# Ten weight slots and five row slots in place of eight and four, weight pairs two steps earlier, in a two-layer graph kernel on one core

**Trace summary.** One profiled execution on the slowest core, in us unless ns is written; L12 is line 12 of the kernel. 1 busy time (PEld: TensorE's weight loads), 2 busy tenths in 40 slices (PEclk: granted clock), 3 DMA queues, 4 the chain that ended last, 5 costly groups with the idle time before them and its releaser, 6 DMA issues.

```text
span 577.8 us, 5251 instructions
## 1 busy us (share of the span) xinstructions
PE 561.4 (97%) x1798; PEld 331.6 (57%) x1798; DVE 491.1 (85%) x542; ACT 507.7 (88%) x464; POOL 82.9 (14%) x74
## 2 busy tenths in 40 slices
PE   9999999999899999999999999999999999889976
PEld 8888888456555655565556555655555565444434
DVE  6777768999879989998999899989998999499742
ACT  5788878799649999989998999899989998999975
POOL 2889999000000000000000000000000000000000
PEclk9999999999899999999999999999999999979999
DMA  5980000689788888888788978887888884435002
GB/s 183 416 353 19 21 0 0 253 339 361 302 304 313 321 295 309 297 325 305 287 319 322 334 276 331 326 300 297 309 314 311 304 301 146 150 145 214 18 36 91
DMA packets 23129, 142.24 MB, mean 246 GB/s; under 512 B 2720, under 2 KB 3136, under 8 KB 6720
## 3 DMA queue, kind: packets, MB, share of 16 engines
q1 hardware_dynamic: 22960, 141.66, 65.3%
q10 hardware_dynamic: 144, 0.26, 0.1%
HBM read 139.81 MB, written 2.10 MB: 246 GB/s over the span
## 4 chain that ended last, share of the span: by engine, by line
PE 78%; ACT 11%; DVE 6%; issue 3%; DMA 2%; SPq 0%; POOL 0%; DVEq 0%; ACTq 0%; POOLq 0%
PE l_ps L444 29%; PE acc_ps L411 12%; PE hw_ps L374 5%; PE hw_ps L380 5%; PE hw_ps L377 5%; PE acc_ps L400 5%; PE acc_ps L402 5%; PE acc_ps L401 5%; ACT wt_pair L565 3%; ACT wt_pair L570 3%; ACT wt_pair L582 3%; DVE wt_pair L721 2%; DMA row_in<-adjT_dram 2%; PE var_ps L428 1%; PE acc_ps L352 1%
## 5 line engine op out<-in xcount | busy, mean ns | idle before, releaser
L444 PE MATMUL l_ps<-wt_pair,msg 128*128 128x512 f32 x504 | 228.1, 597 | 0.0
L444 PEld LDWEIGHTS l_ps<-wt_pair,msg 128*128 128x128 f32 x504 | 96.2, 192 | 111.8 <-issue 110.1
L715 DVE SCALAR_TENSOR_TENSOR wt_pair<-wt_pair 128x2048 f32<-128x2048 f32 x64 | 146.1, 2283 | 0.0
L565 ACT ACTIVATE wt_pair<-wt_pair 128x4096 f32<-128x4096 f32 (+1 forms) x39 | 116.9, 2997 | 8.7 <-DVE wt_pair L715 8.7
L570 ACT ACTIVATE wt_pair<-wt_pair 128x4096 f32<-128x4096 f32 (+1 forms) x39 | 117.3, 3008 | 1.2
L411 PE MATMUL acc_ps<-row_in,x 128*128 128x512 f32 x208 | 93.2, 592 | 0.0
L582 ACT ACTIVATE wt_pair<-wt_pair 128x4096 f32<-128x4096 f32 (+1 forms) x21 | 62.3, 2968 | 31.6 <-DVE wt_pair L721 31.6
L552 ACT ACTIVATE prods<-hw_ps,node 128x128 f32<-128x128 f32 x256 | 73.2, 374 | 17.1 <-PE hw_ps L380 15.6
L708 DVE TENSOR_TENSOR adj_lo<-row_in,adj_hi 128x2048 fp32r<-128x2048 f32 x38 | 87.1, 2292 | 1.3
L721 DVE SCALAR_TENSOR_TENSOR wt_pair<-wt_pair 128x4096 f32<-128x4096 f32 (+1 forms) x21 | 75.7, 3603 | 3.1 <-ACT wt_pair L570 3.1
L675 DVE SCALAR_TENSOR_TENSOR part_acc<-hw_ps,node,part_acc 128x128 f32<-128x128 f32 x224 | 60.7, 343 | 19.3 <-PE hw_ps L380 19.3
(11 more groups left out here) (74 smaller groups left out, 423.7 us busy)
## 6 DMA issues: line engine op xcount, KB each, us to landing
row_in<-adjT_dram SPq DMA_DIRECT2D x64, 1024.0 KB, 6.9
wt_pair<-adjT_dram SPq DMA_DIRECT2D x64, 1024.0 KB, 4.8
x_in<-xT_dram SPq DMA_DIRECT2D x8, 256.0 KB, 3.9
x_row<-xT_dram SPq DMA_DIRECT2D x8, 256.0 KB, 5.9
outT_dram<-sumT SPq DMA_DIRECT2D x7, 256.0 KB, 2.0
W_in<-W_dram SPq DMA_DIRECT2D x3, 256.0 KB, 4.2
W_in<-W_dram ACTq DMA_DIRECT2D x1, 256.0 KB, 3.7
B_sb<-B_dram SPq DMA_DIRECT2D x1, 256.0 KB, 4.1
```

Source lines behind the costliest of these rows:

```text
L444: mm = pe.matmul(l1_ps[:, t % L1_BANKS, :], msg[:, c % 2, k, :], wt[t % WT_RING][:, k, :], start=(k == 0), stop=(k == CH - 1))
L565: act.activation(w, w, ACT.Ln, bias=TINY).then_inc(ln_made, 1)
L715: dve.scalar_tensor_tensor(out=w, in0=w, scalar=1.0, in1=w, op0=ALU.is_lt, op1=ALU.mult).then_inc(mask_made, 1)
```

**Old kernel.**

| | before |
|---|---|
| median of 3 runs | 579.78 us (579.68 to 581.64) |
| profiled execution, its own time | 579.95 us |
| its span in the profile | 577.8 us |
| PE busy | 561.4 us (97%) |
| ACT busy | 507.7 us (88%) |
| DVE busy | 491.1 us (85%) |
| DMA queue q1 | 141.66 MB, 65.3% of 16 engines |
| chain that ended last | PE 78%, ACT 11%, DVE 6%, issue 3%, DMA 2% |

**Reference program.**

```python
# layer 0
node = h @ W1                                   # 4096 x 16
hw   = einsum('nc,kcf->nkf', h, W2)             # 16 products of 128 x 128
x0   = einsum('nk,nkf->nf', node, hw)
x1   = layernorm(x + relu(adj @ x0 + node @ b))
# layer 1
msg     = x1 @ W + B
sens    = exp(-(1/adj - 1)**2 / (2 * 0.5**2))
weights = where(adj < 1.0, sens, 0)
out     = layernorm(x1 + weights @ msg)
```

**Modification.** The weight ring has ten slots, of which four (before two) lie in the memory of the first stage and are loaded at steps 2, 4, 7 and 9. The row ring has five slots. A low part is written over its own row tile, so that the two separate low buffers go, and a row slot is always loaded again after its matmuls. The layer-0 constants move into the memory of the first stage, `x_row` has one buffer, and `B` is kept once and broadcast. The pairs of weight tiles are made two steps sooner, the squares of a pair that VectorE took are now ScalarE's and the other way round, and the last four tiles go alone, not the last eight. Row 1 splits tiles 1, 3, 5 and 7, and no longer tile 4. The messages of the last row are copied one step later.

```diff
-ROW_RING = 4
-WT_RING = 8
-LATE_SLOTS = 2
+ROW_RING = 5
+WT_RING = 10
+LATE_SLOTS = 4
...
-SPLIT_FIRST = (3, 5, 7)
+SPLIT_FIRST = ((3, 5, 7), (1, 3, 5, 7))
...
-LAST_MASKS = (63, 64, 65, 66, 67, 69, 70, 71)
-LAST_STEPS = (64, 65, 66, 67, 68, 70, 71, 72)
-LAST_SQUARES = (65, 67, 68, 70, 71, 73, 74, 75)
-LAST_WEIGHTS = (65, 66, 67, 68, 70, 71, 72, 73)
+LAST_MASKS = (65, 66, 67, 68)
+LAST_STEPS = (66, 67, 68, 69)
+LAST_SQUARES = (67, 68, 69, 70)
+LAST_WEIGHTS = (67, 68, 69, 70)
 LAST_PAIR = 64 - len(LAST_STEPS)
-LATE_AT = (6, 10)
+LATE_AT = (2, 4, 7, 9)
...
     def is_split(i):
-        return i % NB in (SPLIT if i >= NB else SPLIT_FIRST)
+        return i % NB in (SPLIT_FIRST[i // NB] if i < 2 * NB else SPLIT)
     def on_dve(m):
         if in_pair(m):
-            return (m - FIRST_PAIR) % 4 < 2
+            return (m - FIRST_PAIR) % 4 >= 2
         return m >= LAST_PAIR
...
-            step = m + COL_LAG - 4
+            step = m + COL_LAG - 6
...
-    lo_order = [g for g in SPLIT if g in SPLIT_FIRST] + [g for g in SPLIT if g not in SPLIT_FIRST]
+    lo_order = list(dict.fromkeys([i % NB for i in split_tiles]))
...
-        row_in = [sb(f"row_in_{s}", [P, CH, BW]) for s in range(ROW_RING)]
+        with ExitStack() as whole:
+            row_in = [sb(f"row_in_{s}", [P, CH, BW], F32, whole) for s in range(ROW_RING)]
+        row_lo = [sb(f"row_lo_{s}", [P, CH, BW], F32R) for s in range(ROW_RING)]
...
-            adj_lo = [sb(f"adj_lo_{s}", [P, CH, BW], F32R) for s in range(2)]
...
             def load_row_tile(i):
                 before = i - ROW_RING
-                if before >= 0 and is_split(before):
-                    sp.wait_ge(adj_lo_made, split_tiles.index(before) + 1)
-                elif before >= 0:
+                if before >= 0:
                     sp.wait_ge(row_tile_done, before + 1)
...
             def split_row_tile(i):
                 n = split_tiles.index(i)
-                hi, lo = adj_hi[n % 2], adj_lo[n % 2]
+                hi, lo = adj_hi[n % 2], row_lo[i % ROW_RING]
...
+                if i == TILES + 3:
+                    copy_messages(NB - 1)
...
-                if i == TILES + 2:
-                    copy_messages(NB - 1)
...
-                    if remainders:
+                    if remainders and remainders[0] == (i + SPLIT_LEAD) % NB:
                         remainder_of_x0(remainders.pop(0))
```

More of the change, by code:

```diff
@@ L74, in gnn_kernel @@
     TILES = NB * NB
-    assert D == P and xT.shape[1] == N and HALF == 2 and NB == WT_RING
+    assert D == P and xT.shape[1] == N and HALF == 2 and NB <= WT_RING
     def in_pair(m):
@@ L161, in gnn_kernel @@
         sumT = sb("sumT", [P, N])
-        row_in = [sb(f"row_in_{s}", [P, CH, BW]) for s in range(ROW_RING)]
+        with ExitStack() as whole:
+            row_in = [sb(f"row_in_{s}", [P, CH, BW], F32, whole) for s in range(ROW_RING)]
+        row_lo = [sb(f"row_lo_{s}", [P, CH, BW], F32R) for s in range(ROW_RING)]
         wt_pair = [sb(f"wt_pair_{s}", [P, 2, CH, BW]) for s in range((WT_RING - LATE_SLOTS) // 2)]
-        x_row = sb("x_row", [P, 2, BW])
+        x_row = sb("x_row", [P, BW])
         W_sb = sb("W_sb", [P, P])
-        W1_sb = sb("W1_sb", [P, K])
-        W1T_sb = sb("W1T_sb", [K, P])
-        b0_sb = sb("b0_sb", [K, P])
         W1b = sb("W1b", [P, P])
-        B_sb = sb("B_sb", [P, CH, P])
+        B_sb = sb("B_sb", [P, P])
         mean_w = sb("mean_w", [P, P])
@@ L183, in gnn_kernel @@
             part_acc = sb("part_acc", [P, HALF, P], F32, first)
+            W1_sb = sb("W1_sb", [P, K], F32, first)
+            W1T_sb = sb("W1T_sb", [K, P], F32, first)
+            b0_sb = sb("b0_sb", [K, P], F32, first)
         if SPLIT:
             adj_hi = [sb(f"adj_hi_{s}", [P, CH, BW], F32R) for s in range(2)]
-            adj_lo = [sb(f"adj_lo_{s}", [P, CH, BW], F32R) for s in range(2)]
         wt_pair += [sb(f"wt_pair_{s}", [P, 2, CH, BW]) for s in range((WT_RING - LATE_SLOTS) // 2, WT_RING // 2)]
@@ L217, in gnn_kernel @@
         x_in_sem = [sem(f"x_in_{s}") for s in range(2)]
-        x_row_in = [sem(f"x_row_in_{s}") for s in range(2)]
+        x_row_in = sem("x_row_in")
         row_tile_in = [sem(f"row_tile_in_{s}") for s in range(ROW_RING)]
@@ L295, in load_x_row @@
             def load_x_row(r):
-                at_least(sp, y_made, r - 1)
-                sp.dma_start(x_row[:, r % 2, :], block_of(xT, r)).then_inc(x_row_in[r % 2], 16)
+                at_least(sp, y_made, r)
+                sp.dma_start(x_row[:, :], block_of(xT, r)).then_inc(x_row_in, 16)
             def load_x(g):
@@ L311, in _ @@
             sp.dma_start(W_sb[:, :], W).then_inc(const_in, 16)
-            sp.dma_start(B_sb[:, :, :], B).then_inc(const_in, 16)
+            sp.dma_start(B_sb[:, :], B).then_inc(const_in, 16)
             load_x_row(0)
@@ L322, in _ @@
             for i in range(TILES + COL_LAG):
-                if i % NB == 1 and i // NB + 1 < NB:
-                    load_x_row(i // NB + 1)
+                if i % NB == 1 and 1 <= i // NB < NB:
+                    load_x_row(i // NB)
                 if i + ROW_RING < TILES:
@@ L415, in node_bias @@
             def node_bias(r):
-                pe.wait_ge(x_row_in[r % 2], 16 * (r // 2 + 1))
-                pe.matmul(acc_ps[:, r % 2, :], W1b[:, :], x_row[:, r % 2, :], start=False, stop=True).then_inc(acc_done, 1)
+                pe.wait_ge(x_row_in, 16 * (r + 1))
+                pe.matmul(acc_ps[:, r % 2, :], W1b[:, :], x_row[:, :], start=False, stop=True).then_inc(acc_done, 1)
             def centre(r):
@@ L727, in residual @@
                 at_least(dve, x1_added, r)
-                dve.scalar_tensor_tensor(out=y[:, :], in0=acc_ps[:, r % 2, :], scalar=0.0, in1=x_row[:, r % 2, :],
+                dve.scalar_tensor_tensor(out=y[:, :], in0=acc_ps[:, r % 2, :], scalar=0.0, in1=x_row[:, :],
                                          op0=ALU.max, op1=ALU.add).then_inc(y_made, 1)
@@ L751, in copy_messages @@
                 at_least(dve, col_tile_done, (r - 1) * NB)
-                dve.tensor_tensor(msg[:, r % 2, :, :], msg_ps[:, :, :], B_sb[:, :, :], ALU.add).then_inc(msg_copied, 1)
+                dve.tensor_tensor(msg[:, r % 2, :, :], msg_ps[:, :, :], B_sb[:, None, :].to_broadcast([P, CH, P]),
+                                  ALU.add).then_inc(msg_copied, 1)
             def add_part(t):
@@ L884 @@
         "adjT": adjT, "xT": x.T, "W1": W1, "W1T": W1.T, "W2": W2.transpose(1, 0, 2), "b0": b0, "W": W,
-        "B": np.broadcast_to(B, (P, CH, d)),
+        "B": np.broadcast_to(B, (P, d)),
     }
```

**Estimate beforehand.** TensorE was taken to bound the middle (about 150 to 466 us), ScalarE the stretch from about 478 us. Terms -3.8 - 3 - 1 + 0.6, about -7 us, gave 572.8 us, range 567.5 to 579.

**After the run.** Slower: a run takes 0.52% more time than it did.

The changed kernel takes 583.92 us (median of 12 runs), the kernel before in the same rounds 580.9 us: a ratio of 1.0052 (95% interval 1.0038 to 1.0067), slower by half a per cent. Ten of its runs took 582.8 to 585.2 us; the other two, 596.1 and 731.3 us, had a lower granted clock and stand outside the ratio. A gain of 7 us had been forecast.

The account below looks back on a forecast made before the run.

Parts of the forecast that it names:

- ScalarE has room early, and pairs that start two steps sooner remove the 3.8 us wait for the last row's square: At the last row: ScalarE, busy 10.22 of 20 us early, reaches the square some 6 us sooner, removing most of 3.8 us.
- one cause with the stop between 545 and 560 us: From about 478 us: ScalarE as the limit causes both the 3.8 us wait and the 3.5 us at 545 to 560 us.
- The granted clock after that stall recovers, about 1 us: After the stall for the last row's square: the granted clock of 0.92 may recover, about 1 us gained.
- Early, the missing split costs 0.6 us, and VectorE's relief and the late loads come to 0: Early part: the missing split costs TensorE about 0.6 us; relief of VectorE and two more late loads count 0.
- The weights of the last tiles then come before most of the final normalization in ScalarE's queue, which returns about 3 us of the 3.5 between 545 and 560 us: Final normalization: the last tiles' weights stand before most of it in ScalarE's queue, returning about 3 of 3.5 us.
- The way to a slower end: Late loads delay row tiles that all wait for matmuls, and ScalarE's 7 us more limits the end: about 584 us, chance 0.08.
- 7 us more work for ScalarE: Squares of four tiles move to ScalarE, four times 1.81, about 7.2 us; two steps sooner are about 13 us.

**Why the prediction was wrong.**

The main cause of the slowdown: in the changed tail the squares of the last lone tiles stand in VectorE's queue ahead of the add of column tile 56, and each waits for ScalarE; TensorE needs that add for the first product of the final normalization (the centring product), which stands in its own queue ahead of the column tiles from 58 on. TensorE waits 13.5 us there. With the four lists that place the last tiles put back and all else kept, the wait is gone and the kernel takes 571.8 us instead of 583.9; with the same work merely placed at later steps it takes 576.2 us.

The steps of the prediction, one by one:

- *ScalarE has room early, and pairs that start two steps sooner remove the 3.8 us wait for the last row's square.* Right. ScalarE went from 10.22 to 19.87 of 20 us busy between 150 and 170 us, and the wait is gone. It stays away with the old tail put back, so it did not need the lone tile out of its way. But the forecast gave this wait one cause with the stop between 545 and 560 us, and with the old tail those waits of the final normalization are back (4.7 us) while this one is not: they did not hang together.
- *The granted clock after that stall recovers, about 1 us.* Right in kind, too small. From the start of the product that had waited to the messages of the last row, the kernel before took 10.8 us (507.73 to 518.53), the changed kernel 7.7 us for the same products (502.53 to 510.25): 3.1 us. The granted clock of the kernel before reads 0.50 from 507.7 to 512 us and 1.00 from 514 us on. The Trainium skill ("TensorE: Matmul & The Clock Gate", Part 1) states that the array's clock is gated to one of two rates, 1.2 or 2.4 GHz; the trace agrees, with 0.50 and 1.00 of the full clock.
- *Early, the missing split costs 0.6 us, and VectorE's relief and the late loads come to 0.* The cost came (the messages of the first row at 144.77 us against 144.18), but the rest was not 0: the wait for a low part right behind fell from 2.2 to 1.0 us, and the slower clock that followed it in the kernel before (0.52 from 148.4 to 151.7 us) stayed away, so the first column tile starts 2.1 us sooner (149.65 against 151.73). A new wait of 1.1 us for messages at 205.9 us takes half of that, and at step 63 TensorE was 1.2 us ahead. No run parts the missing split from the other early changes.
- *The weights of the last tiles then come before most of the final normalization in ScalarE's queue, which returns about 3 us of the 3.5 between 545 and 560 us.* This step failed, not by its gain but by a cost that the sum puts at nothing. The waits meant did go (three of 1.1 to 1.8 us, 4.6 us in all; how far TensorE's long wait ahead of them helped is not shown). But I followed one queue only. Moving the last tiles ahead of the normalization on ScalarE moved their squares ahead of the adds on VectorE: the add of column tile 56, whose data were there at about 521.4 us, started at 537.83, and TensorE lost 13.5 us of waiting and 2.9 us of slower clock behind it. The Trainium skill ("PSUM — Partial Sum Buffer", Engine vs sequencer instructions) states that the queues of ScalarE and VectorE are strictly first in, first out; the trace agrees, with an add of 0.68 us held up for 16.4 us.
- *The way to a slower end: late loads delay the row tiles, and ScalarE's extra 7 us limit the end, 584 us.* The time came out, but by luck, as the way was another. The loads show no part in it: TensorE waited 1.3 us in all for low parts, against 2.5 before. Nor was it ScalarE's work by itself, since the same work in another order took 7.7 us less; ScalarE's backlog does set when each square can start.

The change adds up by start times on TensorE. Up to the messages of the last row it gains 8.3 us (518.53 to 510.25): the 1.2 us early, 4.0 us for the wait for the last row's square, and 3.1 us for the slower clock behind that. Then the centring product starts 13.7 us later than its place in line (538.57 against 524.87), and the slower clock behind it costs 2.9 us (7.17 us from it to the next centring product, 4.29 us before). From there to the last product the changed kernel takes 30.7 us and the kernel before 36.0 us, 5.3 us less. That makes 13.7 + 2.9 - 5.3 - 8.3 = 3.0 us, the difference of the two spans.

It could have been worked out from durations of the kernel before. Between the last row's square and the Exp of tile 62, ScalarE has six operations on pairs (about 3.6 us each), seven on lone tiles (about 1.85) and a root (1.2): 35.8 us. TensorE in that time has seven column tiles (3.43 each) and two short products (about 0.9 each), 25.8 us, and then asks for an add that stands behind that Exp: a wait of about 10 us, and 3 us more for the square and the add themselves (2.29 and 0.68). Dealing the squares out as before did not help either (586.5 us): the copy of the messages then stood behind the last pair's square, 6.3 us, so the swap of the squares, booked in the forecast as 7 us more work for ScalarE, is not by itself what lost the time.

What stays open: of the 4.4 us between the kernel with the last tiles at later steps (576.2) and the one with the old tail (571.8), the two traces show 2.5 us from column tile 54 to the end (61.3 against 58.8). How these divide between the pair's square on ScalarE and the order that is left, no run shows; the trace has one wait of 5.1 us of the same kind. Nor does a run divide the 8 to 9 us that the rest of the change gains between the earlier pairs, the larger rings, the early splits and the squares dealt out anew.

**What to carry to other kernels.**

When work is moved earlier on one engine, write down for each other engine what now stands ahead of what, and ask of every short instruction that another engine needs (an add, a copy) which waiting instruction is in front of it. An instruction in a strictly ordered queue should be placed at the step at which its input will be there, not at the first step at which it is allowed; with ten weight slots and five row slots TensorE still waited 13.5 us here. And price a stall of TensorE with the slower clock behind it.

**What the runs showed of the hardware that was not expected.**

The loss to the slower clock after a stall did not grow with the stall. In the kernel before, 3.1 us were lost behind a wait of 3.8 us, with the granted clock at 0.50 from 507.7 to 512 us; in the changed kernel 2.9 us behind a wait of 13.5 us, again at 0.50 from 538.5 to 543 us. With the last tiles at later steps, a wait of 5.1 us was followed by 1.8 us lost (6.95 us for products that take 5.15), and there the granted clock still read 1.00 during the wait (533 to 538.2 us) and 0.58 in the 1.8 us behind it. The shortest of these stalls so cost nearly twice its length.
